# Base inverse of the triangular solves: both orientations by transfer, without TensorE transposes

## The chip, the cores and the metric

One Trainium2 chip, one of its cores. The metric is the device time of one execution of the whole program in microseconds; where several runs were made, their median.

## The reference

Four layers run one after the other on x of shape (16, 256, 128) in fp32, each followed by a residual sum and a layer norm: a recurrent attention with 16 heads of 8, a low-rank feed-forward layer, a gated delta rule with 2 heads of 64, and a spectral layer (a product in the Fourier domain). The change concerns the third. Per batch entry and head it runs a recurrence over 256 steps:

```python
def step(S, inp):
    qt, kt, vt, at, bt = inp
    a = at[:, :, None, None]
    b = bt[:, :, None, None]
    Sk = jnp.einsum('bhde,bhe->bhd', S, kt)
    erase = Sk[..., None] * kt[:, :, None, :]
    write = vt[..., None] * kt[:, :, None, :]
    S_new = a * (S - b * erase) + b * write
    out = jnp.einsum('bhde,bhe->bhd', S_new, qt)
    return (S_new, out)
```

## The kernel before

The program has two parts. The first runs the first layer's recurrence for all 16 batch entries. The second, from about 520 us on, takes the other three layers through a loop over 8 pairs of batch entries, and all that follows concerns it.

The third layer's recurrence is solved in chunks of 128 steps: a pair has 2 entries x 2 chunks x 2 heads = 8 systems (`SOLVES`), each a unit lower triangular 128 x 128 matrix A that has to be inverted. The inverse is built by doubling. The 16 x 16 blocks on the diagonal (`BASE`, 8 of them in each system, so 64 blocks) are inverted first, on VectorE, by 15 pairs of a product and a subtraction on 64 partitions x up to 64 elements (`base_inverse`, lines 892 to 903): `diag` holds the blocks of A, `dinv` starts as 64 identities and becomes the inverses. Then three levels (4, 5, 6) merge blocks of 16 to 32, 64 and 128. Each level needs the inverse so far in both orientations, `ti` and its transpose `tt` (128 partitions x 8 x 128 each): TensorE forms M = A·T from `ti` (`a_times_t`), VectorE masks it and writes `m1` (`masked`, L886), TensorE forms T·M from `tt` (`t_times_m`), VectorE subtracts it from `ti` (`merged`, L891), TensorE transposes the new `ti` (`turn_t`, L1582) and ScalarE reads the result back as `tt` (`turned`, L1207). Level 6 is done in halves.

Four stages of different pairs run in one iteration: `dense` (pair n: feed-forward layer, convolution), `entry` (pair e = n-1: projections, norms, decays, the matrices A in `ap`), `inverse` (pair l = n-2: the inverse) and `rest` (pair r = n-3: output, last layer). Of eleven iterations, eight hold an inverse; in the first of them `rest` has no pair yet, in the last two `dense` has none any more, and in the last `entry` has none. The middle four are two passes of a hardware loop over two iterations, the others are written out. The order on each engine is the order in the source, and each engine waits on semaphores in that order.

What lies around the change, in the order of one iteration:

- SP's queue moves the blocks: after `ap` is ready (L523) eight transfers of 8 KB write the diagonal blocks to a scratch tensor in device memory, and one of 64 KB (L525) brings them back as 64 partitions x 256, `diag`. After the base inverse one transfer of 64 KB (L515) writes `dinv` out, and eight of 8 KB (L518) bring it back into the diagonal blocks of `tt`, in pieces of 64 bytes.
- VectorE runs the base inverse in three pieces between other work, the last one (steps 8 to 14) directly ahead of L945, which scales the keys and queries by their norms.
- TensorE comes to the inverse after the decay sums (`head1`, with `bv_ready`). It waits for `tt_in`, the landing of the eight transfers, transposes the eight systems of `tt` into banks 4 and 5 (L1718), and forms M of level 4 as soon as ScalarE has read the transposes into `ti` (L1254). Between M and T·M of level 4 stand two sets of transposes of keys and queries (L1619) and the output projection of `rest` (L1289 and L1285).
- GpSimd (L659, L662) sets `dinv` to identities and clears the `tt` of the next pair (`tt` has two buffers, `ti` and `dinv` one), at the end of the iteration; the first step of the next base inverse waits for it on `base_step`.

```python
                    for g in range(GROUPS):
                        for j, k in solves(g):
                            x = pe.transpose(tile(bank[4 + g], j), tt[pl][:, k, :], K("ident"))
                        x.then_inc(G["tr_mm"], 1)
                    a_times_t(4)
```

The program's helper `mm` gives all matrix products the line L1285.

## Time and profile before

| | |
|---|---|
| median of 3 runs | 936.4 us (936.26 to 937.88) |
| the profiled execution | 934.97 us, its span 933.2 us |
| TensorE | busy 766.5 us (82%), 3778 matmuls |
| VectorE | busy 631.9 us (68%) |
| ScalarE | busy 296.4 us (32%) |
| GpSimd | busy 369.5 us (40%) |
| mean granted clock of TensorE | 0.928 |
| DMA queue of the transfers (q1) | 13.18 MB, 7.0% of 16 engines |

Busy times are those of the union of an engine's instructions over the whole span, both parts of the program together. Matmuls are pipelined, so a busy TensorE is not one at its peak. In the rows below PE is TensorE, PEld its weight load, DVE VectorE, ACT ScalarE, POOL GpSimd, SPq the queue of transfers that SyncE issues. A matrix product or a transpose of 128 x 128 counts as one matmul here or as two, by how the program's fp32 products are issued; the number behind x is the count of instructions in the row. A bracket at a row's end is the engine's idle time ahead of it and what ended it. A granted clock of 1.00 is 2.4 GHz, one of 0.50 is 1.2 GHz.

### The profile page before, as it was taken

Reading aid. Unit: us, or ns where it says so; the run is one execution under the profiler, and the core shown is the slowest. Engines: PE = TensorE matmul, PEld = TensorE weight load, DVE = VectorE, ACT = ScalarE, POOL = GpSimd, SP = SyncE. Lnnn points to the kernel's source line nnn. Section 1 sums busy time; section 2 is a strip of 40 time slices with the busy share of each in tenths; the row PEclk is TensorE's granted clock in tenths of the full one; section 3 lists DMA queues with packets and bytes.
Section 4 is the critical chain, followed back from the end, with each engine's and each line's share of the span. In section 5 each row is a group of like instructions: output and inputs, shape, how many; then the busy total and the mean of one; then the engine's idle time right before and its main releaser. Section 6 shows DMA issues by size and latency. Waiting matters only on the chain.

```text
span 933.2 us, 11304 instructions
## 1 busy us (share of the span) xinstructions
PE 766.5 (82%) x3778; PEld 502.6 (54%) x3778; DVE 631.9 (68%) x1569; ACT 296.4 (32%) x467; POOL 369.5 (40%) x420
## 2 busy tenths in 40 slices
PE   9878787879788988888768787979898888869694
PEld 6434344434445755556334474757666675747473
DVE  2588888887766676665334576777778877666452
ACT  3623332333251430021323514343433433312110
POOL 0476666776778798754001111111112112111000
PEclk9889998999897999989889799999999999979797
DMA  7101010101010100000000000000000001010100
GB/s 226 24 1 23 1 22 1 22 1 22 1 23 1 24 0 1 1 0 1 0 1 0 7 6 6 8 17 7 19 6 3 20 2 22 1 23 1 23 11 13
DMA packets 63157, 13.82 MB, mean 15 GB/s; under 512 B 52976, under 2 KB 62400, under 8 KB 62848
## 3 DMA queue, kind: packets, MB, share of 16 engines
q1 hardware_dynamic: 63104, 13.18, 7.0%
q8 instruction: 25, 0.41, 0.2%
q14 instruction: 28, 0.23, 0.1%
HBM read 7.93 MB, written 5.24 MB: 14 GB/s over the span
## 4 chain that ended last, share of the span: by engine, by line
PE 27%; issue 24%; DVE 23%; POOL 15%; DMA 4%; ACT 3%; SPq 2%; POOLq 0%; DVEq 0%; ACTq 0%
PE bank L1285 18%; PE bank L1426 4%; DVE S L774 3%; POOL Z L597 3%; POOL Z L594 3%; PE bank L1432 3%; DVE Z L766 2%; DVE work L864 2%; POOL rn L645 2%; POOL rstdF L638 1%; DVE work L903 1%; DVE work L900 1%; DMA work<-blocks 1%; SPq L523 1%; DVE work L916 1%
## 5 line engine op out<-in xcount | busy, mean ns | idle before, releaser
L1285 PE MATMUL bank<-work 128*128 128x128 f32 (+4 forms) x1280 | 150.7, 291 | 49.6 <-DVE work L925 14.8
L1285 PEld LDWEIGHTS bank<-work 128*128 128x128 f32 (+2 forms) x1280 | 126.0, 179 | 92.0 <-issue 21.2
L1285 PE MATMUL bank<-work,C 128*128 128x256 f32 (+5 forms) x432 | 155.6, 465 | 13.0 <-DVE work L726 6.2
L1426 PE MATMUL bank<-Z,C 128*128 128x512 f32 x160 | 93.4, 668 | 38.9 <-POOL Z L594 38.9
L1285 PEld LDWEIGHTS bank<-work,C 128*128 128x128 f32 (+1 forms) x432 | 82.9, 203 | 68.9 <-issue 33.8
L594 POOL TENSOR_TENSOR Z<-S,work 128x576 f32<-128x576 f32 x80 | 100.1, 1251 | 47.6 <-DVE S L774 46.5
L774 DVE TENSOR_REDUCE S<-Z 128x64 f32<-128x320 f32 (+1 forms) x176 | 106.9, 608 | 13.0 <-DVE Z L770 0.5
L638 POOL TENSOR_TENSOR rstdB<-vepsB,halfpow 128x4 f32<-128x4 f32 x16 | 16.1, 1008 | 189.1 <-DVE vepsB L859 189.1
L597 POOL TENSOR_TENSOR Z<-S,work 128x320 f32<-128x320 f32 x96 | 75.8, 790 | 37.7 <-DVE S L774 37.2
L1432 PE MATMUL bank<-Z,C 128*128 128x256 f32 x192 | 67.4, 435 | 22.9 <-POOL Z L597 22.7
L766 DVE TENSOR_TENSOR Z<-bank,work 128x512 f32<-128x512 f32 x80 | 54.6, 682 | 26.6 <-PE bank L1426 26.2
L638 POOL TENSOR_TENSOR rstdF<-vepsF,halfpow 128x4 f32<-128x4 f32 x16 | 16.9, 1054 | 137.6 <-DVE vepsF L859 137.6
L770 DVE TENSOR_TENSOR Z<-bank,work 128x256 f32<-128x256 f32 x96 | 40.1, 417 | 42.8 <-PE bank L1432 42.5
L1285 PE MATMUL bank<-work,w 128*128 128x512 f32 x128 | 65.0, 645 | 3.0 <-ACT work L1211 2.3
L645 POOL TENSOR_TENSOR rn<-n2m,halfpow 128x16 f32<-128x16 f32 x8 | 23.2, 2900 | 94.4 <-DVE n2m L933 94.4
L1432 PEld LDWEIGHTS bank<-Z,C 128*128 128x128 f32 x192 | 31.8, 207 | 43.0 <-POOL Z L597 39.8
L1426 PEld LDWEIGHTS bank<-Z,C 128*128 128x128 f32 x160 | 26.1, 205 | 48.2 <-POOL Z L594 48.2
L1285 PE MATMUL bank<-W,work 128*128 128x128 f32 (+1 forms) x256 | 48.6, 314 | 1.4 <-ACT work L1229 1.4
L1285 PEld LDWEIGHTS bank<-W,work 128*128 128x128 f32 x256 | 41.2, 200 | 6.8 <-ACT work L1229 5.0
L1285 PEld LDWEIGHTS bank<-work,w 128*128 128x128 f32 x128 | 24.7, 203 | 32.4 <-issue 24.0
L1098 ACT ACTIVATE work<-work 128x512 f32<-128x512 f32 x64 | 34.1, 615 | 23.0 <-PE bank L1285 16.6
L900 DVE TENSOR_TENSOR work<-work 64x15 f32<-64x15 f32 (+7 forms) x120 | 23.6, 197 | 25.4 <-DMA work<-blocks 21.9
(189 smaller groups left out, 1352.8 us busy)
## 6 DMA issues: line engine op xcount, KB each, us to landing
values<-work SPq DMA_DIRECT2D x8, 256.0 KB, 2.3
work<-values SPq DMA_DIRECT2D x32, 64.0 KB, 3.0
out_dram<-work SPq DMA_DIRECT2D x8, 256.0 KB, 2.3
xtb<-in_xT_dram SPq DMA_DIRECT2D x1, 1792.0 KB
C<-in_consts_dram SPq DMA_DIRECT2D x1, 1280.0 KB
blocks<-work SPq DMA_DIRECT2D x64, 8.0 KB, 1.5
work<-blocks SPq DMA_DIRECT2D x64, 8.0 KB, 1.7
W<-in_mats_dram SPq DMA_DIRECT2D x1, 768.0 KB
```

The lines of the kernel that those rows point to most:

```text
L594: pool.tensor_tensor(Z4[h][:], S[h][:].unsqueeze(3).to_broadcast([P, BH, D0, RANK + 1]), A4[p][:, ns, :].unsqueeze(2).to_broadcast([P, BH, ...
L597: pool.tensor_tensor(Z[h][:], S[h][:].unsqueeze(3).to_broadcast([P, BH, D0, 5]), A[p][:, k, bs, :].unsqueeze(2).to_broadcast([P, BH, D0, 5 ...
L638: pool.tensor_tensor(rstd[st][:], veps[st][:], halfpow[:, 0:TILES].unsqueeze(2), ALU.pow).then_inc(ln_pow[st], 1)
L645: pool.tensor_tensor(rn[:], n2m[:], halfpow[:], ALU.pow).then_inc(G["rn_ready"], 1)
L766: v.tensor_tensor(z[:, :, :, 0:RANK], bank[h][:].rearrange("p (b v y) -> p b v y", y=RANK, v=D0), B4[p][:, ns, :].unsqueeze(2).to_broadcas ...
L770: v.tensor_tensor(z[:, :, :, 0:4], bank[h][:, 0:4 * BH * D0].rearrange("p (b v y) -> p b v y", y=4, v=D0), B[p][:, k, BH * h:BH * h + BH, ...
L774: v.tensor_reduce(S[h][:], z[:], AX.X, ALU.add).then_inc(s_ready[h], 1)
L900: v.tensor_tensor(prod, diag[:, j:j + 1, j + 1:BASE].to_broadcast([DIAG * SOLVES, j + 1, w]), dinv[:, 0:j + 1, j:j + 1].to_broadcast([DIAG ...
L1098: a.activation(cut(vm[p].rearrange("p d c h k -> p (d c) h k")).rearrange("p n h k -> p (n h) k"), cut(vx.rearrange("p d c h -> p (d c) h" ...
L1285: return pe.matmul(o, w, x, start=start, stop=stop)
L1426: nc.tensor.matmul(bank[h][:].rearrange("p (n y) -> p n y", y=RANK), K("sum8"), Z4[h][:, :, :, 0:RANK].rearrange("p b v y -> p (b v) y"), ...
L1432: nc.tensor.matmul(bank[h][:, 0:4 * BH * D0], K("sum8"), Z[h][:, :, :, 0:4].rearrange("p b v y -> p (b v) y"), start=False, stop=True, ski ...
```

## The change

The base inverse comes back from the scratch tensor into `ti` too, by eight transfers of its own, so that TensorE no longer transposes `tt` and ScalarE no longer reads the transposes. For that, VectorE copies `dinv` with its two inner axes exchanged into `dinvT` behind the last step; both are written out by one transfer of 128 KB; the eight transfers into `ti` are issued ahead of those into `tt`. TensorE's first product waits for `ti_in`, and the wait for `tt_in` moves to T·M of level 4. As `ti` is now only written in its diagonal blocks, GpSimd clears it together with `tt`, and as `ti` has one buffer, GpSimd waits ahead of that for the last product that reads it, M of level 6 (`m1_mm`). The last step of the base inverse now counts on `base_step` instead of `dinv_ready`, which the copy gives.

```diff
-        blocks = [nc.dram_tensor(f"blocks{w}", (NB // PAIR, DIAG, SOLVES, BASE, BASE), F32, kind="Internal").ap() for w in range(2)]
+        blocks = [nc.dram_tensor(f"blocks{w}", (NB // PAIR, DIAG, SOLVES, BASE, BASE) if w == 0 else (NB // PAIR, DIAG, SOLVES, 2, BASE, BASE), F32, kind="Internal").ap() for w in range(2)]
...
-        dinv = carve(BASE, BASE)[0:DIAG * SOLVES]
+        dboth = carve(2, BASE, BASE)[0:DIAG * SOLVES]
+        dinv, dinvT = dboth[:, 0], dboth[:, 1]
...
-                    sp.dma_start(scratch(1, l).rearrange("q k i j -> (q k) i j"), dinv).then_inc(G["dinv_out"], 16)
+                    sp.dma_start(scratch(1, l).rearrange("q k w i j -> (q k) w i j"), dboth).then_inc(G["dinv_out"], 16)
                     sp.wait_ge(G["dinv_out"], 16 * (l + 1))
                     for q in range(DIAG):
-                        sp.dma_start(block_of(q, tt[alt[2]]), scratch(1, l)[q].rearrange("k i j -> i k j")).then_inc(G["tt_in"], 16)
+                        sp.dma_start(block_of(q, ti), scratch(1, l)[q, :, 1].rearrange("k i j -> i k j")).then_inc(G["ti_in"], 16)
+                    for q in range(DIAG):
+                        sp.dma_start(block_of(q, tt[alt[2]]), scratch(1, l)[q, :, 0].rearrange("k i j -> i k j")).then_inc(G["tt_in"], 16)
...
+                    if inverse:
+                        pool.wait_ge(G["m1_mm"], INV * (l + 1))
...
+                    pool.memset(ti, 0.0)
                     pool.memset(tt[alt[1]], 0.0).then_inc(G["base_step"], 1)
...
-                        v.tensor_tensor(below, below, prod, ALU.subtract).then_inc(G["dinv_ready" if j == BASE - 2 else "base_step"], 1)
+                        v.tensor_tensor(below, below, prod, ALU.subtract).then_inc(G["base_step"], 1)
...
                     base_inverse(range(8, BASE - 1))
+                    v.wait_ge(G["base_step"], (l + 1) * (2 * BASE - 1))
+                    v.tensor_copy(dinvT, dinv.rearrange("p i j -> p j i")).then_inc(G["dinv_ready"], 1)
...
-                if inverse:
-
-                    for g in range(GROUPS):
-                        a.wait_ge(G["tr_mm"], INV * l + g + 1)
-                        a.activation(ti[:, g * GS:(g + 1) * GS].rearrange("p a t -> p (a t)"), bank[4 + g][:], ACT.Copy).then_inc(G["ti0_ready"], 1)
...
-                            pe.wait_ge(G["ti0_ready"], GROUPS * l + g + 1)
+                            pe.wait_ge(G["ti_in"], 16 * DIAG * (l + 1))
...
-                    pe.wait_ge(G["tt_in"], 16 * DIAG * (l + 1))
                     if not isinstance(l, int) or l > 0:
                         pe.wait_ge(G["ttf"], GROUPS * l)
-                    for g in range(GROUPS):
-                        for j, k in solves(g):
-                            x = pe.transpose(tile(bank[4 + g], j), tt[pl][:, k, :], K("ident"))
-                        x.then_inc(G["tr_mm"], 1)
                     a_times_t(4)
...
                 if inverse:
+                    pe.wait_ge(G["tt_in"], 16 * DIAG * (l + 1))
                     t_times_m(4)
```

On TensorE, in the second iteration of the hardware loop, from the last decay sum to the transposes of the keys, the order before was (line, instruction, output and inputs, shape, what it waits for; L1718 are the transposes of `tt`, the products behind them M of level 4):

```order
L1285 MATMUL bank<-work,C 128x512 [waits bv_ready]
L1713 REGISTER_ALU
L1718 MATMUL bank<-C,work 128x128 [waits ttf,tt_in]
L1718 MATMUL bank<-C,work 128x128 x7
L1567 REGISTER_ALU
L1285 MATMUL bank<-work 128x128 [waits ti0_ready]
L1285 MATMUL bank<-work 128x128 x3
L1567 REGISTER_ALU
L1285 MATMUL bank<-work 128x128 [waits ti0_ready]
L1285 MATMUL bank<-work 128x128 x3
L1619 MATMUL bank<-C,work 128x128 [waits scan]
```

and it is now, with line numbers 3 higher:

```order
L1288 MATMUL bank<-work,C 128x512 [waits bv_ready]
L1570 REGISTER_ALU [waits ttf]
L1288 MATMUL bank<-work 128x128 [waits ti_in]
L1288 MATMUL bank<-work 128x128 x3
L1288 MATMUL bank<-work 128x128 [waits ti_in]
L1288 MATMUL bank<-work 128x128 x3
L1622 MATMUL bank<-C,work 128x128 [waits scan]
```

The eight transposes are gone, and M of level 4 stands directly behind the decay sum.

On SP's queue, in the first iteration with an inverse (written out), the transfers around the inverse were (shape of one transfer; L515 writes `dinv` out, L518 brings it into `tt`, L523 are the diagonal blocks of the next pair):

```order
L515 DMA blocks<-work 64x256 [waits dinv_ready]
L518 DMA work<-blocks 16x8x16 [waits dinv_out]
L518 DMA work<-blocks 16x8x16 x7
L523 DMA blocks<-work 16x8x16 [waits ap_ready]
L523 DMA blocks<-work 16x8x16 x7
```

and are now:

```order
L516 DMA blocks<-work 64x512 [waits dinv_ready]
L519 DMA work<-blocks 16x8x16 [waits dinv_out]
L519 DMA work<-blocks 16x8x16 x7
L521 DMA work<-blocks 16x8x16 x8
L526 DMA blocks<-work 16x8x16 [waits ap_ready]
L526 DMA blocks<-work 16x8x16 x7
```

The eight into `tt` (L521) stand behind eight into `ti` (L519), ahead of the next pair's diagonal blocks.

On GpSimd, in the same second iteration of the hardware loop, the re-initialisation at the end of an iteration was:

```order
L657 REGISTER_ALU [waits u_mm]
L659 TENSOR_TENSOR work<-C,zeros 64x256 [waits tt_in]
L662 MEMSET work 128x1024
L637 REGISTER_ALU
L638 TENSOR_TENSOR rstdB<-vepsB,halfpow 128x4 [waits ln_epsB]
```

and is now:

```order
L660 REGISTER_ALU [waits u_mm]
L662 REGISTER_ALU [waits tt_in]
L664 TENSOR_TENSOR work<-C,zeros 64x256 [waits m1_mm]
L667 MEMSET work 128x1024
L668 MEMSET work 128x1024
L640 REGISTER_ALU
L641 TENSOR_TENSOR rstdB<-vepsB,halfpow 128x4 [waits ln_epsB]
```

A second clearing stands behind the first, and all three instructions stand behind the product of level 6.

## Rows read from the trace of the kernel before

**Rows 1.** Busy time by stretch: two iterations of the pair loop, all engines.
```profile
core 0: us, PE busy (x) PEld busy (x) DVE busy (x) ACT busy (x) POOL busy (x), PEclk, DMA share, GB/s
649.84:699.75 49.91, 44.45 (x296) 32.54 (x295) 38.49 (x130) 19.30 (x31) 8.62 (x7) 0.97 0.06 12
699.75:748.80 49.05, 43.01 (x296) 31.79 (x295) 38.51 (x130) 19.30 (x31) 8.65 (x7) 1.00 0.06 11
```

**Rows 2.** Line L1718, the transposes: durations, who waited for them.
```profile
L1718 PE MATMUL bank<-C,work x64: 272/273/330, 546.9 to 885.6; 128*128 128x128 f32 x64
...
  ACT work L1254: 19.9, 8
```

**Rows 3.** Timeline, fifth inverse: start, us, instruction, [idle before it <-releaser].
```profile
734.42 1.27 DVE L945 TENSOR_TENSOR work<-bank,rn 128x512 f32<-128x512 f32 x2
...
735.74 0.39 PEld L1285 LDWEIGHTS bank<-work,C 128*128 128x128 f32 x2 [0.46 <-DVE work L945]
...
736.54 3.66 SPq L518 DMA_DIRECT2D work<-blocks  x8
...
742.33 1.04 PE L1718 MATMUL bank<-C,work 128*128 128x128 f32 x8
...
743.62 2.05 PE L1285 MATMUL bank<-work 128*128 128x128 f32 x16 [0.25 <-ACT work L1254]
...
745.41 1.28 DVE L886 TENSOR_TENSOR work<-bank,C 128x512 f32<-128x512 f32 x2
...
747.71 1.95 PE L1285 MATMUL bank<-work 128*128 128x128 f32 x16
...
748.80 0.69 DVE L891 TENSOR_TENSOR work<-work,bank 128x512 f32<-128x512 f32 x1 [2.12 <-PE bank L1285]
```

**Rows 4.** VectorE's groups by form: busy us, mean ns of one, idle.
```profile
L998 DVE TENSOR_TENSOR work<-work 128x256 f32<-128x256 f32 x8 | 3.4, 423 | 0.0
...
L900 DVE TENSOR_TENSOR work<-work 64x64 f32<-64x64 f32 x8 | 1.7, 216 | 0.3
```

**Rows 5.** DMA issues (KB, us to landing); then line L518 alone, ns.
```profile
values<-work SPq DMA_DIRECT2D x8, 256.0 KB, 2.3
...
blocks<-work SPq DMA_DIRECT2D x8, 64.0 KB, 2.0
...
L518 SPq DMA_DIRECT2D work<-blocks x64: 316/380/1440, 541.6 to 883.0; - x64
...
DMA to landing us min/median/max: 1.5/1.7/2.9
```

**Rows 6.** Timeline around GpSimd's re-initialisation, one iteration earlier.
```profile
709.09 2.21 PE L1285 MATMUL bank<-work 64*128 64x256 f32 x24
...
711.07 0.72 POOL L659 TENSOR_TENSOR work<-C,zeros 64x256 f32<-64x256 f32 x1
...
711.74 0.94 POOL L662 MEMSET work<- 128x1024 f32 x1
...
725.38 0.17 DVE L900 TENSOR_TENSOR work<-work 64x15 f32<-64x15 f32 x1 [1.48 <-DMA work<-blocks]
```

**Rows 7.** Timeline of the first inverse.
```profile
550.08 1.29 DVE L886 TENSOR_TENSOR work<-bank,C 128x512 f32<-128x512 f32 x2
...
551.00 1.95 PE L1285 MATMUL bank<-work 128*128 128x128 f32 x16
```

**Rows 8.** Timeline of the last inverse.
```profile
879.64 3.75 SPq L518 DMA_DIRECT2D work<-blocks  x8
...
884.82 1.09 PE L1718 MATMUL bank<-C,work 128*128 128x128 f32 x8 [2.20 <-DMA work<-blocks]
...
889.38 1.95 PE L1285 MATMUL bank<-work 128*128 128x128 f32 x16
```

**Rows 9.** Timeline, TensorE's four matmuls after L925, in two iterations.
```profile
728.16 0.71 PE L1285 MATMUL bank<-work 128*128 128x128 f32 x4 [1.41 <-DVE work L925]
...
872.64 1.22 PE L1285 MATMUL bank<-work 128*128 128x128 f32 x4 [4.44 <-DVE work L925]
```

More of the change, by code:

```diff
@@ L371, in layers_kernel @@
             "scan kq_tr kq_ready nq_ready gram_mm ap_ready "
-            "diag_out diag_in base_step dinv_ready dinv_out tt_in tr_mm ti0_ready m1_mm m1_ready x_mm ti_ready tt_ready ttf v_mm bv_ready nr_mm x2s_ready rhs_ready u_mm u_ready "
+            "diag_out diag_in base_step dinv_ready dinv_out tt_in tr_mm ti_in m1_mm m1_ready x_mm ti_ready tt_ready ttf v_mm bv_ready nr_mm x2s_ready rhs_ready u_mm u_ready "
             "r_mm rst_ready o1_mm cell_ready w2_mm x2f_ready out_mm outf_ready tok3 x3_ready tok4").split()}
@@ L507, in scratch @@
                 x = blocks[w]
-                return x[n] if isinstance(n, int) else x[bass.ds(n, 1)].rearrange("o q k i j -> (o q) k i j")
+                return x[n] if isinstance(n, int) else x[bass.ds(n, 1)].rearrange(("o q k i j -> (o q) k i j", "o q k w i j -> (o q) k w i j")[w])
             def body(pair, alt, live):
@@ L898, in base_inverse @@
                         below = dinv[:, 0:j + 1, j + 1:BASE]
-                        v.wait_ge(G["base_step"], l * (2 * BASE - 2) + 2 * j + 1)
+                        v.wait_ge(G["base_step"], l * (2 * BASE - 1) + 2 * j + 1)
                         v.tensor_tensor(prod, diag[:, j:j + 1, j + 1:BASE].to_broadcast([DIAG * SOLVES, j + 1, w]),
                                         dinv[:, 0:j + 1, j:j + 1].to_broadcast([DIAG * SOLVES, j + 1, w]), ALU.mult).then_inc(G["base_step"], 1)
-                        v.wait_ge(G["base_step"], l * (2 * BASE - 2) + 2 * j + 2)
-                        v.tensor_tensor(below, below, prod, ALU.subtract).then_inc(G["dinv_ready" if j == BASE - 2 else "base_step"], 1)
+                        v.wait_ge(G["base_step"], l * (2 * BASE - 1) + 2 * j + 2)
+                        v.tensor_tensor(below, below, prod, ALU.subtract).then_inc(G["base_step"], 1)
                 def scans(h, src):
@@ L1205, in turned @@
                     for g in range(GROUPS):
-                        a.wait_ge(G["tr_mm"], INV * l + GROUPS * (lev - FIRST + 1) + g + 1)
+                        a.wait_ge(G["tr_mm"], (INV - GROUPS) * l + GROUPS * (lev - FIRST) + g + 1)
                         a.activation(tt[alt[2]][:, g * GS:(g + 1) * GS].rearrange("p a t -> p (a t)"), bank[4 + g][:], ACT.Copy).then_inc(G["tt_ready"], 1)
```

## The prediction

> **What bounds the kernel now.** I read the busy time by stretch first, one iteration of the pair loop each [rows 1]. An iteration runs in 49.05 us at a granted clock of 1.00 (2.4 GHz). TensorE is busy for 43.01 us of it and VectorE for 38.51: no engine is full, so an iteration is a chain that passes between engines, and an edit pays only where it shortens that chain. Next come the transposes' own line and its waits [rows 2]. In all, ScalarE waited 19.9 us for them, eight times, once per inverse. The timeline of the fifth inverse [rows 3] shows what matters: the transposes start at 742.33, the first product with `ti` at 743.62, the product T·M of level 4 at 747.71, and VectorE stands idle for 2.12 us until that is there, at 748.80. So at this place TensorE's chain decides, though the masked product on VectorE (745.41) has no idle time ahead of it.
>
> **The change, part by part.**
>
> *Transposes and ScalarE's reads go.* From 742.33 to 743.62 is 1.29 us on TensorE's own path [rows 3]: 1.04 of transposes, 0.25 of waiting for ScalarE. The transposes take the same in every iteration (272 to 330 ns each [rows 2]). ScalarE's two reads are off the path once nobody waits for them, and cost nothing either way.
>
> *VectorE gets a copy of 64 partitions x 256 elements* between the last step of the base inverse and L945. No row shows a transposing copy. Above, 0.42 us: a VectorE operation on 256 elements per partition takes 423 ns; below, 0.22: one on 64 elements takes 216 ns [rows 4]. I take 0.42, the row with the same count, and 0.02 for the wait on the step ahead of it, as between the steps. What is queued behind it is L945, and TensorE waits for that already: its weight load at 735.74 stood idle until L945 was through, and from there to 742.33 the timeline lists no wait of TensorE for another engine [rows 3]. So the whole 0.44 passes to TensorE. Net: 1.29 - 0.44 = 0.85 us a pair.
>
> The row gives no second price for a copy. The Trainium skill, "VectorE: DVE Perf Modes", section "Mode 2×_2P — use both read ports for one tensor", says that a copy from SBUF to SBUF can handle two fp32 elements a cycle; by that the copy would be about 0.29 us (an estimate from that page) and the total gain about 6.0 us (8 x 0.13 more) in place of 5.0. No row here shows it.
>
> *The write-out doubles to 128 KB.* Today's 64 KB lands in 2.0 us, and one of 256 KB in 2.3 [rows 5], so it costs 0 to 0.3 more.
>
> *`ti` comes by eight transfers of the form that `tt` has today.* Those eight issue from 736.54 for 3.66 us [rows 3] and land 1.7 after their issue [rows 5]; the last one's issue begins at about 739.8 and lands at 741.5. In the new kernel that is 741.5 + 0.44 + 0.3 = 742.2 at the latest. TensorE comes at 742.33 + 0.44 = 742.8: hidden, with 0.5 us to spare.
>
> *`tt` follows in eight more*, 8 x 0.46 = 3.7 us later: 745.9 at the latest. T·M wants it at 747.71 - 0.85 = 746.9: hidden, with 0.9 to spare. VectorE's masked product moves back by the copy to 745.85, and its first half (0.64 us) is ready at 746.5, also ahead of 746.9, by 0.4. If either cover is gone, that part of the 0.85 is lost.
>
> *GpSimd waits for the product of level 6 and clears `ti` as well.* That product ends by 711.3 (709.09 + 2.21), GpSimd's re-initialisation now begins at 711.07 [rows 6]. It starts 0.2 us later and takes 0.72 + 2 x 0.94 us: through at 713.9. The first reader is the next base inverse, at 725.38. Nothing waits. The extra 0.94 costs nothing while that cover of 11 us stands.
>
> *SP's queue:* eight more issues, free at about 744.9; its next work, the diagonal blocks of the following pair, comes with the end of the iteration. Nothing waits.
>
> *By iteration.* In the first inverse (no output stage yet) T·M stood directly behind VectorE: its masked product began at 550.08, its first half was through at 550.7, and T·M ran at 551.00 [rows 7]. VectorE is 0.44 later there, and nothing is won: +0.4. The second to the seventh have the form of the fifth: 6 x -0.85 = -5.1. In the last one TensorE waits 2.20 us for transfers [rows 8], and little work stands between the first product and T·M. Its `tt` lands last: first issue 879.64 + 0.54, fifteen issues of 0.47 (3.75 / 8), 1.7 to land: 888.9, where T·M began at 889.38; with the weights' load -0.3. Sum: 0.4 - 5.1 - 0.3 = **-5.0 us**. The profiled execution took 934.97 (its span of 933.2 and 1.8 around it), so 930.0; it lies 1.4 below the median of 936.4, which gives **931.4 us**. Within 0.2% (1.9 us) a measurement of this kernel can't tell it from no change.
>
> **The rivals.**
>
> *The second set of transfers is late* and T·M waits for it where it waited for transposes. For it: the longest of 64 issues took 1440 ns where the median is 380, and the longest landing 2.9 us where 1.7 is usual [rows 5]; sixteen in a row meet this more often. Against it: 0.9 us of cover. To lose the whole 0.85, `tt` has to be 1.8 us late in each iteration. Then about 936.4.
>
> *The clock falls where TensorE is left waiting: slower.* In the last iteration the wait ahead of the first product grows from 2.20 to about 2.7 us. After an idle time of 4.44 us four matmuls took 1.22 us at the lower level (1.2 GHz) where the same four take 0.71 [rows 9]. The product of 2.05 us would take about 3.5, T·M as much more. An iteration at a granted clock of 0.97 took 49.91 us, one at 1.00 took 49.05 [rows 1]: 0.86 for one such stretch. It decides from six further stretches on, as 6 x 0.86 = 5.2 eats the gain; with one in every inverse and the last one's 3 us the time is 931.4 + 6.9 + 3.0 = 941. Against it: in the steady iterations TensorE loses 1.04 us of work out of 43 and gets no new wait. The Trainium skill, "TensorE: Matmul & The Clock Gate", section "Part 1: The HAM clock gate", says that the throttled state is the default and that activity releases it; this speaks against taking work off TensorE, and the 1.22 against 0.71 us agrees with it.
>
> *VectorE is the bound of this stage: slower.* It has no idle time ahead of the masked product at 745.41; were it the bound throughout, each inverse would cost the copy and give nothing back: 8 x 0.44 = 3.5, so 939.9. Against it: the 2.12 us of idle time at 748.80. The copy moves both engines alike, so its length does not decide; VectorE does from the point where its way from the base inverse to the masked product grows by 0.4 us more than TensorE's, and it turns the gain into a loss from 1.25 us (0.4 + 0.85).
>
> *The copy is hidden.* Then the whole 1.29 counts: 7 x 1.29 = 9.0, so 927.4. Against it: TensorE waits for L945 now.
>
> **How the numbers follow.** Forecast 0.66, late transfers 0.13, clock 0.10, VectorE 0.06, copy hidden 0.05. The forecast's own ends: the copy at 0.22 (8 x 0.2 = 1.6 better) and one or two low stretches fewer (0.86 each) give 928.5; one or two more such stretches, a late landing of 1.2 us in two iterations, or the lower clock in the last inverse alone give 936.2. The range is 928.5 to 936.2; beyond it lie most of the clock and VectorE cases and the hidden copy. Faster by over 0.2% is under 934.5: of the forecast 0.61, of the late transfers 0.05, of the clock 0.03, and the hidden copy 0.05, together 0.74. Within 0.2%: 0.05 + 0.06 + 0.03 + 0.01 = 0.15. Slower: 0.02 + 0.04 + 0.05 = 0.11.
>
> **What would show it.** Right: no transposes of `tt` and no ScalarE reads behind them; a copy of 64 x 256 of 0.3 to 0.45 us eight times; an iteration of about 48.2 us at a clock of 1.00; TensorE's first product with `ti` 0.85 us earlier against the base inverse's start; T·M without a wait for transfers in the steady iterations. Wrong: T·M waiting for transfers there, L945 later by more than 0.5 us, VectorE's idle time of 2.12 us gone, or more stretches at the lower clock.

## The result and the profile after

The changed kernel took **932.0 us** (median of 22 runs, 926.36 to 941.09), the kernel before beside it 936.9 (22 runs, 932.72 to 942.4): a ratio of **0.9948 [0.9929, 0.9967]**, 4.9 us less, where the forecast said 5.0. Two later measurements of the same kernel gave 0.9951 [0.9921, 0.9981] and 0.9919 [0.9885, 0.9952]. The number was met; the way to it was not as forecast in two places, and the traces show only some 3 us of the 5 where the change acts. Two of the 22 runs of the change (941.03 and 941.09) and six runs of the kernel before in the third measurement count as slow; without them the three differences of the medians are 5.5, 4.0 and 5.9 us.

Lines of the new kernel: L906 and L909 are the base inverse (L900, L903 before), L948 the copy, L953 is L945 before, L516 the write-out, L519 and L521 bring in `ti` and `tt`, L892 and L897 are the masked and the merged product (L886, L891), L1288 is the helper behind most of TensorE's products (L1286 to L1295 in the experiments). The second to the seventh inverse are called the steady ones.

Busy time by stretch, the change, from the merged product of level 4 of one inverse to that of the next, third to fifth inverse:

```profile
core 0: us, PE busy (x) PEld busy (x) DVE busy (x) ACT busy (x) POOL busy (x), PEclk, DMA share, GB/s
647.67:696.60 48.93, 43.47 (x288) 31.98 (x287) 38.88 (x132) 18.21 (x29) 9.54 (x8) 0.97 0.08 15
696.60:745.90 49.30, 44.16 (x288) 31.52 (x287) 38.98 (x131) 18.21 (x29) 9.56 (x8) 0.97 0.08 13
```

Both hold a piece at the lower clock. A second profile of the change has two iterations (fourth to sixth inverse) at a granted clock of 1.00, as the second of [rows 1]:

```profile
702.81:751.21 48.40, 42.54 (x288) 30.84 (x287) 38.88 (x131) 18.22 (x29) 9.57 (x8) 1.00 0.08 14
751.21:800.08 48.87, 42.40 (x288) 30.93 (x287) 38.78 (x131) 16.92 (x27) 9.54 (x8) 1.00 0.08 14
```

48.40 and 48.87 stand against 49.05 before and the 48.2 of the forecast: 0.65 and 0.18 gained, not 0.85. Why they differ is seen in the timeline of the third inverse (change, first profile; start, duration, instruction, idle before it):

```profile
624.50 0.17 DVE L906 TENSOR_TENSOR work<-work 64x15 f32<-64x15 f32 x1 [1.74 <-DMA work<-blocks]
...
633.67 0.37 DVE L948 COPY work<-work 64x256 f32<-64x256 f32 x1
633.97 1.27 DVE L953 TENSOR_TENSOR work<-bank,rn 128x512 f32<-128x512 f32 x2
...
634.21 0.55 SPq L516 DMA_DIRECT2D blocks<-work  x1
636.69 4.24 SPq L519 DMA_DIRECT2D work<-blocks  x8
641.02 3.88 SPq L521 DMA_DIRECT2D work<-blocks  x8
...
642.42 2.05 PE L1288 MATMUL bank<-work 128*128 128x128 f32 x16 [0.47 <-DMA work<-blocks]
644.86 1.28 DVE L892 TENSOR_TENSOR work<-bank,C 128x512 f32<-128x512 f32 x2
646.51 2.01 PE L1288 MATMUL bank<-work 128*128 128x128 f32 x16
...
647.66 0.69 DVE L897 TENSOR_TENSOR work<-work,bank 128x512 f32<-128x512 f32 x1 [1.52 <-PE bank L1288]
```

All offsets here are counted from the first instruction of the base inverse: 725.38 in the fifth inverse before [rows 6], 624.50 here. L953 stands at 9.47, where L945 stood at 9.04 [rows 3, 6]: the copy costs 0.43, as forecast. TensorE's first product stands at 17.92 (before: 18.24), but only because it waited 0.47 us for the transfers into `ti`; without that it would stand at 17.45, the forecast's place. The merged product stands at 23.16 (23.42): 0.26 won.

In the fifth inverse of the second profile TensorE did not wait:

```profile
728.43 0.17 DVE L906 TENSOR_TENSOR work<-work 64x15 f32<-64x15 f32 x1 [1.48 <-DMA work<-blocks]
...
745.84 2.05 PE L1288 MATMUL bank<-work 128*128 128x128 f32 x16
...
750.02 2.05 PE L1288 MATMUL bank<-work 128*128 128x128 f32 x16
751.21 0.69 DVE L897 TENSOR_TENSOR work<-work,bank 128x512 f32<-128x512 f32 x1 [1.14 <-PE bank L1288]
```

First product at 17.41, so 0.83 earlier; T·M at 21.59 (before 22.33), merged product at 22.78, 0.64 earlier. And in the sixth inverse of the first profile it is T·M that waits, for `tt`:

```profile
794.16 1.72 PE L1288 MATMUL bank<-work 128*128 128x128 f32 x13 [1.22 <-DMA work<-blocks]
```

The transfers of the change by line (ns of an issue, then us from issue to landing):

```profile
L519 SPq DMA_DIRECT2D work<-blocks x64: 316/338/763, 539.0 to 879.9; - x64
...
DMA to landing us min/median/max: 1.5/1.7/2.2
```

```profile
L521 SPq DMA_DIRECT2D work<-blocks x64: 316/409/1533, 542.6 to 883.7; - x64
...
DMA to landing us min/median/max: 1.5/1.7/3.5
```

The usual landing is as before [rows 5]. The landing of 3.5 us is in the sixth inverse and cost it its gain; the issue of 1533 ns is in the seventh, where T·M waited for no transfer.

The last inverse lost. Timeline, then the granted clock of its first product (columns as above):

```profile
866.07 0.17 DVE L906 TENSOR_TENSOR work<-work 64x15 f32<-64x15 f32 x1 [1.48 <-DMA work<-blocks]
...
881.68 3.62 PE L1288 MATMUL bank<-work 128*128 128x128 f32 x16 [2.37 <-DMA work<-blocks]
...
886.47 1.95 PE L1288 MATMUL bank<-work 128*128 128x128 f32 x16
...
887.56 0.69 DVE L897 TENSOR_TENSOR work<-work,bank 128x512 f32<-128x512 f32 x1 [1.53 <-PE bank L1288]
```

```profile
881.68:885.00 3.32, 3.32 (x15) 3.32 (x16) 0.69 (x1) 0.00 (x0) 0.00 (x0) 0.50 0.19 18
```

After a wait of 2.37 us the product ran at 0.50 (1.2 GHz) and took 3.62 us in place of 2.05. The Trainium skill, "TensorE: Matmul & The Clock Gate", section "Part 1: The HAM clock gate", says that activity releases the throttled state; the 3.62 us behind the wait agree. The length of the wait alone does not decide it: in the kernel before, TensorE's wait at this place was 2.20 us [rows 8] and 2.17 us in its second profile, and behind the latter the transposes took 1.09 us and the first product ran at 1.00:

```profile
884.63:886.60 1.97, 1.97 (x17) 1.97 (x18) 0.69 (x1) 0.44 (x1) 0.00 (x0) 1.00 0.00 0
```

In the other two profiles of the change the wait was 2.13 and 2.10 us, no longer than before, and the product took 3.35 us. What makes the difference is not shown.

The copy and the write-out in the lists of groups and of transfers, and GpSimd's re-initialisation of the iteration of the third inverse:

```profile
L948 DVE COPY work<-work 64x256 f32<-64x256 f32 x8 | 3.0, 370 | 0.3
```

```profile
blocks<-work SPq DMA_DIRECT2D x8, 128.0 KB, 2.3
```

```profile
659.30 0.72 POOL L664 TENSOR_TENSOR work<-C,zeros 64x256 f32<-64x256 f32 x1 [0.32 <-PE bank L1288]
659.96 0.95 POOL L667 MEMSET work<- 128x1024 f32 x1
660.85 0.95 POOL L668 MEMSET work<- 128x1024 f32 x1
```

The copy took 0.37 us, between the 0.42 of the nearest row and the 0.29 worked out from the Trainium skill, "VectorE: DVE Perf Modes", section "Mode 2×_2P — use both read ports for one tensor"; on this operand, read with its two inner axes exchanged, the row was nearer. The write-out took the full 0.3 us more. GpSimd is through at 661.80, 12 us ahead of the next base inverse (673.88): hidden, as forecast.

Start of the merged product of level 4 behind the base inverse's first instruction, us, two profiles of the kernel before and three of the change. A dash stands where the base inverse itself was over 0.6 us longer; in each of these cases TensorE ran at the lower clock just ahead of it, and VectorE waited in it for a late product:

| inverse | before | change | difference of means | forecast |
|---|---|---|---|---|
| 1 | 20.70, 20.59 | 21.07, 21.07, 21.05 | +0.4 | +0.4 |
| 2 | 23.94, 23.56 | -, 22.69, - | -1.1 | -0.85 |
| 3 | 23.42, 23.43 | 23.16, 22.91, 23.10 | -0.4 | -0.85 |
| 4 | 23.94, 23.91 | 22.72, -, 22.87 | -1.1 | -0.85 |
| 5 | 23.42, 23.43 | -, 22.78, - | -0.6 | -0.85 |
| 6 | 23.64, 23.47 | 23.90, 23.37, 23.13 | -0.1 | -0.85 |
| 7 | 26.17, 26.22 | 24.91, 25.33, 25.28 | -1.0 | -0.85 |
| 8 | 20.60, 20.61 | 21.50, 21.56, 21.48 | +0.9 | -0.3 |
| sum | | | -3.0 | -5.0 |

The sum leaves out the inverses behind the dashes. With them the second, fourth and fifth differ by +0.3, -0.9 and 0.0, and the sum is -0.8. From the first base inverse to the seventh, TensorE ran at the lower clock for 17.1, 6.8 and 17.1 us in the three profiles of the change and for 10.2 us in both of the kernel before. So one sign of being wrong that the prediction named, more stretches at the lower clock, stands in two profiles of three. Over the runs it does not show: the mean granted clock is 0.925 in 46 runs of the change and 0.925 in the 89 of the kernel before for which it is on record.

### The profile page after: what moved, and what is told of

It reads as the page before. It is cut to its first block, busy times and chain, and to the rows that moved or that the text cites. A ratio compares the mean times of both kernels' runs of the same rounds, so it can differ in the third digit from the quotient of the medians.

```text
span 930.2 us, 11317 instructions
## 1 busy us (share of the span) xinstructions
PE 768.6 (83%) x3714; PEld 500.2 (54%) x3714; DVE 634.6 (68%) x1577; ACT 287.8 (31%) x451; POOL 376.7 (40%) x428
## 4 chain that ended last, share of the span: by engine, by line
PE 29%; DVE 23%; issue 22%; POOL 15%; DMA 4%; ACT 3%; SPq 3%; POOLq 0%; DVEq 0%; ACTq 0%
PE bank L1288 18%; PE bank L1429 5%; DVE S L780 3%; POOL Z L600 3%; POOL Z L597 3%; PE bank L1435 3%; DVE Z L772 2%; DVE work L870 2%; POOL rn L648 2%; DMA work<-blocks 1%; DVE work L909 1%; DVE work L906 1%; POOL work L581 1%; POOL rstdF L641 1%; SPq L526 1%
## 5 line engine op out<-in xcount | busy, mean ns | idle before, releaser
L1288 PE MATMUL bank<-work 128*128 128x128 f32 (+4 forms) x1280 | 153.3, 293 | 52.8 <-DVE work L931 13.6
L1288 PEld LDWEIGHTS bank<-work 128*128 128x128 f32 (+2 forms) x1280 | 128.4, 181 | 98.4 <-issue 25.4
L1288 PE MATMUL bank<-work,C 128*128 128x256 f32 (+5 forms) x432 | 155.8, 466 | 15.3 <-DVE work L732 6.2
L1429 PE MATMUL bank<-Z,C 128*128 128x512 f32 x160 | 100.0, 711 | 31.9 <-POOL Z L597 31.6
L1288 PEld LDWEIGHTS bank<-work,C 128*128 128x128 f32 (+1 forms) x432 | 84.2, 206 | 74.7 <-issue 35.7
L1435 PE MATMUL bank<-Z,C 128*128 128x256 f32 x192 | 66.0, 426 | 23.1 <-POOL Z L600 22.7
L776 DVE TENSOR_TENSOR Z<-bank,work 128x256 f32<-128x256 f32 x96 | 40.0, 417 | 40.1 <-PE bank L1435 39.7
L1288 PE MATMUL bank<-work,w 128*128 128x512 f32 x128 | 62.4, 622 | 3.0 <-ACT work L1219 2.3
L1288 PE MATMUL bank<-W,work 128*128 128x128 f32 (+1 forms) x256 | 49.5, 317 | 1.4 <-ACT work L1237 1.4
L1288 PEld LDWEIGHTS bank<-W,work 128*128 128x128 f32 x256 | 41.9, 204 | 6.8 <-ACT work L1237 4.8
L1106 ACT ACTIVATE work<-work 128x512 f32<-128x512 f32 x64 | 34.1, 615 | 26.4 <-PE bank L1288 19.4
L1288 PEld LDWEIGHTS bank<-work,w 128*128 128x128 f32 x128 | 24.5, 202 | 32.5 <-issue 24.4
L906 DVE TENSOR_TENSOR work<-work 64x15 f32<-64x15 f32 (+7 forms) x120 | 23.7, 197 | 26.1 <-DMA work<-blocks 22.5
```

Source lines behind the costliest of these rows:

```text
L776: v.tensor_tensor(z[:, :, :, 0:4], bank[h][:, 0:4 * BH * D0].rearrange("p (b v y) -> p b v y", y=4, v=D0), B[p][:, k, BH * h:BH * h + BH, ...
L906: v.tensor_tensor(prod, diag[:, j:j + 1, j + 1:BASE].to_broadcast([DIAG * SOLVES, j + 1, w]), dinv[:, 0:j + 1, j:j + 1].to_broadcast([DIAG ...
L1106: a.activation(cut(vm[p].rearrange("p d c h k -> p (d c) h k")).rearrange("p n h k -> p (n h) k"), cut(vx.rearrange("p d c h -> p (d c) h" ...
L1288: return pe.matmul(o, w, x, start=start, stop=stop)
L1429: nc.tensor.matmul(bank[h][:].rearrange("p (n y) -> p n y", y=RANK), K("sum8"), Z4[h][:, :, :, 0:RANK].rearrange("p b v y -> p (b v) y"), ...
L1435: nc.tensor.matmul(bank[h][:, 0:4 * BH * D0], K("sum8"), Z[h][:, :, :, 0:4].rearrange("p b v y -> p (b v) y"), start=False, stop=True, ski ...
```

## The experiments

The first pair of profiles misled me. There the stretch from the first base inverse's start to the end was 401.8 us before and 402.1 after (the expectations below count it 0.2 us shorter), as if the change had gained nothing where it acts. So theory A was the forecast, and theory B that the transfers come late and give nothing there, the gain being elsewhere. Every ratio below is to the kernel before, run on the same chip.

**The change again**, with no edit. Expected: 

> The changed kernel once more, for a second profile. Theory A (as forecast): the eight inverses give the time back, 0.85 us each; the stretch from the first base inverse to the end takes 396 to 399 us in the profile where it took 401.6 before, and T*M of level 4 comes 0.6 us or more earlier against the base inverse's start in iterations at full clock. Theory B (transfers late): the eight transfers of ti land after TensorE is ready, so an iteration at full clock gains 0 to 0.2 us only, the stretch takes 400 to 402.5 us again, and what the median gained is found ahead of the first base inverse, where the two programs are alike, or in stretches at the lower clock. Time by both: 929 to 935.

Measured: 931.17 us, 0.9951 [0.9921, 0.9981], and a stretch of 396.3 us.

**The kernel before against itself**, with no edit. Expected: 

> The kernel before against itself: the ratio that no change gives, and a second profile of it. Both theories: ratio 0.998 to 1.002. The time ahead of the first base inverse (531.6 us in the first profile, 528.2 in that of the change, where the programs are alike there) shows how far that part moves by itself; theory B expects it to spread over 3 us or more in profiles of whatever kernel, theory A expects a spread of under 1.5 us.

Measured: 935.05 us, 0.9992 [0.9959, 1.0024]; a stretch of 402.3. The part ahead of the first base inverse, where the programs are alike, took 531.4 and 529.3 us in the profiles of the kernel before and 528.1, 536.5 and 527.7 us in those of the change: it spreads by more than the 3 us that theory B named, and theory A's 1.5 us did not hold. One kernel's stretch moved by 5.8 us from profile to profile: in the first profile of the change the lower clock fell just ahead of the second and the fifth base inverse (564.2 to 574.4 and 717.8 to 721.2 us). Two profiles alone cannot carry a verdict of a few us here; the table above, inverse by inverse, does. It takes the strong form of B away, and the full size of A.

**Two queues.** The odd diagonal blocks of both sets are issued by ScalarE's queue (the helpers `block_of` and `scratch` move out of SyncE's part, not shown):

```diff
-                    for q in range(DIAG):
+                    for q in range(0, DIAG, 2):
...
+                    a.wait_ge(G["dinv_out"], 16 * (l + 1))
+                    for q in range(1, DIAG, 2):
+                        a.dma_start(block_of(q, ti), scratch(1, l)[q, :, 1].rearrange("k i j -> i k j")).then_inc(G["ti_in"], 16)
+                    for q in range(1, DIAG, 2):
+                        a.dma_start(block_of(q, tt[alt[2]]), scratch(1, l)[q, :, 0].rearrange("k i j -> i k j")).then_inc(G["tt_in"], 16)
```

Expected: 

> The change with half of the sixteen transfers (odd diagonal blocks) issued from ScalarE's queue, so that ti and tt land some 2 and 4 us earlier; all else as changed. Theory A: both sets had time to spare (0.5 and 0.9 us), nothing waits for them, time equal to the change within 1 us. Theory B: TensorE's wait ahead of the first product goes (0.5 us in the third inverse), T*M is 0.5 to 0.7 us earlier in the middle iterations and 1 to 2 us in the last, time 4 to 6 us below the change, 926 to 928.

Measured: 923.69 us, 0.9862 [0.9824, 0.9901]. Expected of a repeat: 

> The change with both sets from two queues, once more: 922 to 926, ratio 0.984 to 0.989 to the kernel before, if the first measurement holds; 928 or more if that was chance.

Measured: 925.95 us, 0.9894 [0.986, 0.9929]. Both medians lie below that of the change on the same chip, by 7.5 and 4.3 us. From the first of the two profiles, the fifth inverse, which begins at 718.16:

```profile
730.32 1.87 SPq L519 DMA_DIRECT2D work<-blocks  x4
730.32 1.95 ACTq L1259 DMA_DIRECT2D work<-blocks  x4
...
735.44 1.95 PE L1295 MATMUL bank<-work 128*128 128x128 f32 x16
...
738.51 1.28 DVE L892 TENSOR_TENSOR work<-bank,C 128x512 f32<-128x512 f32 x2
739.42 1.73 PE L1295 MATMUL bank<-work 128*128 128x128 f32 x14
740.52 0.69 DVE L897 TENSOR_TENSOR work<-work,bank 128x512 f32<-128x512 f32 x1 [0.73 <-PE bank L1295]
```

The four issues of each queue run side by side, `ti` is in 1.5 us earlier (15.88 in place of 17.37), nothing waits for a transfer, and the merged product stands at 22.36: 1.06 earlier than before. VectorE now stands idle for 0.73 us only, as in the first inverse. But TensorE has no idle time ahead of T·M: it comes there at 739.42 straight from its other work, when the first half of VectorE's masked product has been ready since 739.15 (738.51 + 0.64). TensorE's way still decides, by 0.27 us. In the last inverse the merged product comes at 18.09 in place of 21.5: the wait is 0.25 us, the clock stays up.

The Trainium skill, "DMA: Bandwidth & Descriptors", section "Issuing engines are not separate DMA queues", says that issuing from several engines saves only the time that the sequencer takes, usually small beside the transfer. The first half agrees: a landing takes 1.6 us from SyncE's queue and 1.8 us from ScalarE's in the median, where it took 1.7. The second does not fit this burst: one queue's sixteen issues took 4.24 + 3.88 us (third inverse above), a landing 1.7.

**No copy.** The second orientation is not formed; the transfers and the rest stay. The last step of the base inverse signals `dinv_ready` again, as in the kernel before (not shown).

```diff
...
-                    v.wait_ge(G["base_step"], (l + 1) * (2 * BASE - 1))
-                    v.tensor_copy(dinvT, dinv.rearrange("p i j -> p j i")).then_inc(G["dinv_ready"], 1)
```

Expected: 

> The change without VectorE's copy: the second orientation is not formed, what lies in its place is written out and brought back, so the inverses are not right; all waits else as in the change. Prices the copy. Theory A: 0.44 us for each inverse on TensorE's path, 3 to 4 us below the change, about 928. Theory B: the copy with its hand-over delays L945 by 0.63 us and the write-out by 0.77; without it the transfers land 0.6 to 0.8 earlier, 5 to 6 us below the change, about 926.

Measured: 928.75 us, 0.9896 [0.9844, 0.9948], over 6 runs from 920.48 to 934.14. The direction fits a copy on the path; the interval overlaps the change's, so the time alone settles nothing. The profile does. From its first inverse:

```profile
533.13 0.17 DVE L906 TENSOR_TENSOR work<-work 64x15 f32<-64x15 f32 x1 [6.64 <-DMA work<-blocks]
...
551.79 1.28 DVE L892 TENSOR_TENSOR work<-bank,C 128x512 f32<-128x512 f32 x2
553.78 0.69 DVE L897 TENSOR_TENSOR work<-work,bank 128x512 f32<-128x512 f32 x1 [0.72 <-PE bank L1286]
```

The merged product stands at 20.65, where it stood before (20.70 and 20.59), against 21.05 to 21.07 with the copy: the first inverse's +0.4 is the copy. In the third inverse the masked product stands at 20.02 against 20.35.

**Doubled transposes** in the kernel before:

```diff
                     for g in range(GROUPS):
-                        for j, k in solves(g):
-                            x = pe.transpose(tile(bank[4 + g], j), tt[pl][:, k, :], K("ident"))
+                        for _ in range(2):
+                            for j, k in solves(g):
+                                x = pe.transpose(tile(bank[4 + g], j), tt[pl][:, k, :], K("ident"))
```

Expected: 

> The kernel before, with each group's transposes of the base inverse done twice into the same banks (the result does not change). Theory 1 (TensorE's path through the transposes decides from the second inverse on, as the forecast said): 1.04 us more in each of seven inverses, +7, so about 942 and a ratio near 1.0075. Theory 2 (VectorE or the transfers decide there, and removing the transposes gains nothing by itself): below +2, ratio below 1.002.

Measured: 941.02 us, 1.0058 [1.0025, 1.0092], so +4.7. The transposes are on the path; theory 2 falls. Its fourth inverse shows why the size is below 7:

```profile
695.68 1.91 PE L1719 MATMUL bank<-C,work 128*128 128x128 f32 x16
697.43 2.03 PE L1285 MATMUL bank<-work 128*128 128x128 f32 x16
```

From the first transpose to the first product it is 1.75 us, against 1.29 with eight: back to back, eight more take 0.9 us, and TensorE's wait for ScalarE (0.25 us) has gone behind them. So I had mis-sized the edit: 7 times 0.46 is 3.2.

**Two queues without the change**, in the kernel before:

```diff
-                    for q in range(DIAG):
+                    for q in range(0, DIAG, 2):
...
+                    a.wait_ge(G["dinv_out"], 16 * (l + 1))
+                    for q in range(1, DIAG, 2):
+                        a.dma_start(block_of(q, tt[alt[2]]), scratch(1, l)[q].rearrange("k i j -> i k j")).then_inc(G["tt_in"], 16)
```

Expected: 

> The kernel before, with the four odd diagonal blocks of the tt transfers issued from ScalarE's queue, the four even ones from SyncE's. Theory 1 (before the change transfers are waited for in the last inverse alone, 2.2 us): -2 to -3, so about 932.5, ratio 0.997. Theory 2 (what two queues gained together with the change is a gain of the queues alone): -7 or more, at most 928.

Measured: 934.8 us, 0.9977 [0.9949, 1.0004], so 1.5 less, and not told apart from none. In the steady inverses the merged product stands where it stood (23.43 in the third); only the last wins 1.0, where TensorE's wait for transfers shrinks from 2.20 [rows 8] to 1.02 us:

```profile
887.18 1.09 PE L1723 MATMUL bank<-C,work 128*128 128x128 f32 x8 [1.02 <-DMA work<-blocks]
```

So what two queues gain, they gain together with the change.

**`tt` ahead of `ti`.** In the change, the two loops of transfers swapped:

```diff
-                    for q in range(DIAG):
-                        sp.dma_start(block_of(q, ti), scratch(1, l)[q, :, 1].rearrange("k i j -> i k j")).then_inc(G["ti_in"], 16)
                     for q in range(DIAG):
                         sp.dma_start(block_of(q, tt[alt[2]]), scratch(1, l)[q, :, 0].rearrange("k i j -> i k j")).then_inc(G["tt_in"], 16)
+                    for q in range(DIAG):
+                        sp.dma_start(block_of(q, ti), scratch(1, l)[q, :, 1].rearrange("k i j -> i k j")).then_inc(G["ti_in"], 16)
```

Expected: 

> The change, with the eight tt transfers issued ahead of the eight ti transfers. Theory 1 (ti lands just when TensorE wants it, no time to spare): the first product moves from about 17.2 us after the base inverse's start to 21.3, +3.5 in each of six inverses, +2 to +4 in the first and the last, and more stretches at the lower clock: 952 to 962, ratio 1.018 to 1.03. Theory 2 (the transfers have time to spare, as the forecast said, or another wait decides): +3 or less.

Measured: 969.47 us, 1.0358 [1.0292, 1.0424], 7 us more than even theory 1 said. From its third inverse, which begins at 637.61:

```profile
659.34 3.68 PE L1288 MATMUL bank<-work 128*128 128x128 f32 x16 [4.28 <-DMA work<-blocks]
...
666.16 0.69 DVE L897 TENSOR_TENSOR work<-work,bank 128x512 f32<-128x512 f32 x1 [2.41 <-PE bank L1288]
```

The product starts at 21.73, near the 21.3 expected, but takes 3.68 us in place of 2.05: the clock rival of the prediction, here in a steady iteration, behind a wait of 4.28 us. In the third inverse of the change it took 2.05.

**Copy on ScalarE**, with two queues:

```diff
-                    v.wait_ge(G["base_step"], (l + 1) * (2 * BASE - 1))
-                    v.tensor_copy(dinvT, dinv.rearrange("p i j -> p j i")).then_inc(G["dinv_ready"], 1)
...
+                    a.wait_ge(G["base_step"], (l + 1) * (2 * BASE - 1))
+                    a.activation(dinvT, dinv.rearrange("p i j -> p j i"), ACT.Copy).then_inc(G["dinv_ready"], 1)
```

Expected: 

> The change with two queues, and with the transposing copy done by ScalarE instead of VectorE. Theory 1 (with the transfers early VectorE's way to the masked product decides, and the copy lies on it with 0.3 to 0.4 us): -0.3 to -0.4 in each of seven inverses against two queues, about 921.5, ratio 0.984 to the kernel before. Theory 2 (the hand-over to ScalarE delays the transfers by as much as VectorE wins, or ScalarE comes late): 923.5 to 926.

Measured: 925.0 us, 0.987 [0.9825, 0.9914]; by time no different from two queues. From its fifth inverse, which begins at 722.38:

```profile
731.54 0.64 ACT L1256 ACTIVATE work<-work 64x256 f32<-64x256 f32 x1 [0.21 <-DVE work L909]
...
742.40 1.29 DVE L892 TENSOR_TENSOR work<-bank,C 128x512 f32<-128x512 f32 x2
...
744.41 0.69 DVE L897 TENSOR_TENSOR work<-work,bank 128x512 f32<-128x512 f32 x1 [0.72 <-PE bank L1295]
```

ScalarE's copy is slower (0.64), but against two queues the first product stands at 16.95 instead of 17.28, the masked one at 20.02 instead of 20.35 and the merged one at 22.03 instead of 22.36: 0.33 us of VectorE's copy are on the path of both engines. The 921.5 us of theory 1 was not reached. In the last inverse, where transfers decide, it costs 0.3 (18.38).

**The change a third time.** Expected: 

> The change once more, for a third measurement and a third profile. Theory 1 (the mechanism holds at about half its size: six inverses gain 0.1 to 0.9 us each, the first loses 0.5, the last 0.9): the stretch from the first base inverse's start to the end is 396 to 399 us where no base inverse falls into the lower clock, and the time is 930 to 933, ratio 0.995 to 0.997. Theory 2 (the gain is a matter of the clock ahead of the loop): a stretch of 401 or more in a profile without low clock in the base inverses.

Measured: 930.23 us, 0.9919 [0.9885, 0.9952], a little better than theory 1's range of ratios; a stretch of 399.3, with the lower clock just ahead of two base inverses.

**The last wait filled.** More filling matmuls ahead of the last inverse's first product:

```diff
-                        keep_busy(bank[1], 2)
+                        keep_busy(bank[1], 5)
```

Expected: 

> The change, with three more of the matmuls that fill TensorE's wait ahead of the last inverse's first product (five in place of two). Theory 1 (in the last inverse the clock falls in the longer wait): the first product takes 2.05 us in place of 3.35 to 3.62, the merged product of level 4 starts at 20.2 or earlier in place of 21.3 after the base inverse's start, and the time is about 1 lower than the change's, 929 to 932. Theory 2 (the transfers alone make the last inverse late): it stays at 21.3.

Measured: 933.64 us, 0.9954 [0.9912, 0.9996]: no gain. Its last inverse begins at 865.99:

```profile
881.74 2.02 PE L1288 MATMUL bank<-work 128*128 128x128 f32 x16
...
886.82 2.05 PE L1288 MATMUL bank<-work 128*128 128x128 f32 x16 [1.72 <-DMA work<-blocks]
888.01 0.69 DVE L897 TENSOR_TENSOR work<-work,bank 128x512 f32<-128x512 f32 x1 [3.52 <-PE bank L1288]
```

The first half of theory 1 holds: with the wait filled the product takes 2.02 us, so in the change the idle wait is a condition of the lower clock; it is not the only one, as the waits of 2.20 and 2.17 us in the kernel before show. The second half does not: in this profile one transfer of `tt` took 3.1 us to land, T·M waited 1.72 us for it, and the merged product came at 22.02, later than in the change. What it would be with usual landings was not seen.

**Only `tt` on two queues.** `ti` again from SP's queue alone:

```diff
-                    for q in range(0, DIAG, 2):
+                    for q in range(DIAG):
                         sp.dma_start(block_of(q, ti), scratch(1, l)[q, :, 1].rearrange("k i j -> i k j")).then_inc(G["ti_in"], 16)
...
-                    for q in range(1, DIAG, 2):
-                        a.dma_start(block_of(q, ti), scratch(1, l)[q, :, 1].rearrange("k i j -> i k j")).then_inc(G["ti_in"], 16)
```

Expected: 

> The change, with only the four odd tt transfers moved to ScalarE's queue; ti comes from SyncE's queue as before. Theory 1 (the late first product, that is ti, costs most of what two queues gain in the steady inverses): tt lands at about 19.5 and T.M never waits, but the first product stays at 17.2 to 18; 928 to 930. Theory 2 (tt is what comes late): nearly all of what two queues gain, 923.5 to 926.

Measured: 930.0 us, 0.9944 [0.992, 0.9969], as theory 1 said: `tt` is in by 19.4 to 20.1 in the steady inverses, T·M waits for none, and the time is still the change's (930.23 on the same chip). So `tt` alone gains little, and in the last inverse `ti` makes 3.2 us (21.25 here, 18.09 there). In the steady inverses single profiles do not part the two sets: in the fifth the merged product stands at 22.78 in the change, 22.52 here and 22.36 with both sets on two queues.

## Why the prediction held in its number and not in its steps

- **Transposes and ScalarE's reads, 1.29 us on TensorE's path: held.** Where no transfer was waited for, the first product came 0.83 earlier; with the transposes doubled the kernel lost 4.7 us.
- **The copy, 0.44: held**, at 0.43 on L953 and 0.37 for the instruction; 0.33 of it reaches the masked product of a steady inverse.
- **"Hidden, with 0.5 us to spare" (`ti`) and "with 0.9 to spare" (`tt`): failed.** `ti` was in at 16.7 to 18.0 in the steady inverses whose base inverse ran undisturbed; forecast were 16.8 at the latest and a want at 17.4. In the fifth inverse of the second profile it was 17.37. The write-out starts 0.12 later than the forecast's 0.44 (9.70 against 9.14 before); the first issue follows the landing by 0.16 us where it was 0.02; and the eight issues take 4.02 us (4.24 in the third inverse above) for 3.66. `tt` was in at 21.3 to 22.7, forecast 20.5 and wanted at 21.5. TensorE waited for `ti` in the third inverse of all three profiles (0.47, 0.29 and 0.27 us), and T·M for `tt` in the sixth of two (1.22 and 0.74 us), the prediction's own sign of being wrong. Six inverses gained 4.3 us in place of 5.1, those behind a dash left out: the rival of late transfers, in part.
- **The last inverse, -0.3: failed, at +0.9.** I took T·M's wait for the last landing as its end. The landing came in time (19.26), but T·M began at 20.40 (19.51 before): the first product starts earlier than before (15.61 us), but runs at half the clock, and ends later. The prediction named this as a rival and a bound, not as the likely case, and for a wait grown to about 2.7 us; the wait stayed at 2.10 to 2.37.
- **First inverse +0.4: held** (+0.4). **GpSimd hidden: held.**
- **The sum.** The traces give -3.0 in place of -5.0 without the inverses behind a dash, and -0.8 with them; the stretch from the first base inverse to the end is 2.8 us shorter in the mean of the profiles; the times give -4.9, -4.0 and -6.3. What the rest is stays open, so that the number was met to 0.1 us is in part luck. In two of the three profiles of the change the tail behind the last merged product is 2.5 us shorter (40.1 us against 42.6 to 42.7 in both profiles of the kernel before and in the first of the change), with 18.3 us at the lower clock from the last base inverse on in place of 21.4; in the mean that is 1.7 us, but three profiles cannot show that it is the rule, and no run here sets that clock apart.
- **VectorE as the bound, copy hidden:** VectorE bounds T·M in the first inverse alone, as forecast; with two queues it comes within 0.27 us of it in a steady one. The copy is not hidden in either.
- **The range.** Its upper end of 936.2 does not follow from the cases that are named for it: the dearest, the lower clock in the last inverse, is priced at 3.0 us and gives 934.4. The result does not hang on it.

## What to carry to other kernels

When a computed path is replaced by transfers, count the slack of the last landing against the consumer with the new issue times and hand-overs in it, and treat less than about a microsecond of slack as none: here 0.5 us was eaten by three small terms, and `tt`, with 0.9 to spare, came 0.8 to 2.2 us later than forecast. Split such a burst over a second queue as part of the edit; alone it gave 1.5 us here, not told apart from none, with the change 4 to 7. And compare chains event by event from a common start: whole stretches of one kernel moved by 5.8 us from one profile to the next.

## What was not expected of the hardware

One SP queue's eight 8 KB issues into `ti` took 3.64 to 4.42 us in the steady inverses of the three profiles of the change and 3.64 in the last. Two queues issue side by side, four each in 1.87 and 1.95 us in the fifth inverse. The last inverse's first product, behind a wait of some 2 us, ran at half the clock at least in part in all three profiles of the change (3.62, 3.35, 3.35 us in place of 2.05); behind the same wait filled with matmuls it did not (2.02), and behind an idle wait of 2.17 us in the kernel before it did not either (granted 1.00).
